# First attention: scores issued in pairs with one wait each, and the group's output copied out of PSUM by VectorE instead of ScalarE

### What is the reference?

```python
Q = (x @ Wq.T).reshape(b, s, H, D)          # H = 32, D = 8, s = 512
K = (x @ Wk.T).reshape(b, s, KVH, D)        # KVH = 8
V = (x @ Wv.T).reshape(b, s, KVH, D)
Q = _apply_rope(Q, cos, sin)
K = _apply_rope(K, cos, sin)
K = jnp.repeat(K, rep, axis=2)
V = jnp.repeat(V, rep, axis=2)
scores = jnp.einsum('bqhd,bkhd->bhqk', Q, K) / math.sqrt(D)
probs = jax.nn.softmax(scores, axis=-1)
out = jnp.einsum('bhqk,bkhd->bqhd', probs, V).reshape(b, s, H * D)
return out @ Wo.T
```

### What does the change do?

The PE program gets a helper `pair`, which waits once and issues two score matmuls. Each pair now stands ahead of the maxima unit that it used to follow, and the third score of a step no longer goes out before the wait for the fourth. The copy `ps_o` to `o` moves from ScalarE (after the exponentials of kt = 0) to VectorE, where it stands between the reductions m = 0 and m = 1.

```diff
+                    def pair(ready, n, u, kt, i):
+                        exp_done(*ready)
+                        score(n, u, kt, i)
+                        score(n, u, kt, i + 1)
+
+                    pair((n, 0, 3), n, u, 1, 0)
                     ahead_maximum(0)
-                    exp_done(n, 0, 2)
-                    score(n, u, 1, 0)
-                    exp_done(n, 0, 3)
-                    score(n, u, 1, 1)
+                    pair((n, 1, 0), n, u, 1, 2)
                     ahead_maximum(1)
-                    score(n, u, 1, 2)
-                    exp_done(n, 1, 0)
-                    score(n, u, 1, 3)
                     values(n, u, 0)
                     if follow:
                         exp_done(n, 1, 1)
                         turn(n + 1, u1)
 
+                    pair((n, 1, 3), n, u, 2, 0)
                     ahead_maximum(2)
-                    exp_done(n, 1, 2)
-                    score(n, u, 2, 0)
-                    exp_done(n, 1, 3)
-                    score(n, u, 2, 1)
-                    ahead_maximum(3)
                     if follow:
                         pe.wait_ge(s_turned, n + 2)
-                    score(n, u, 2, 2)
-                    exp_done(n, 2, 0)
-                    score(n, u, 2, 3)
+                    pair((n, 2, 0), n, u, 2, 2)
+                    ahead_maximum(3)
                     values(n, u, 1)
 
+                    pair((n, 2, 2), n, u, 3, 0)
                     ahead_maximum(4)
-                    ...
+                    pair((n, 3, 0), n, u, 3, 2)
                     ahead_maximum(5)
-                    ...
                     values(n, u, 2)
 
+                    if follow:
+                        pe.wait_ge(s_shift[u1], 32 * (i + (u + 1) // SLOTN) + 32)
+                        pair((n, 3, 2), n + 1, u1, 0, 0)
                     ahead_maximum(6)
                     if follow:
-                        ...
+                        pair((n + 1, 0, 0), n + 1, u1, 0, 2)
                     ahead_maximum(7)
-                    ...
                     values(n, u, 3)
@@ scalar
-                        if kt == 0 and not first:
-                            keep_output(n - 1, (u + 1) % 2)
@@ vector
+                def keep_output(n, w):
+                    dve.wait_ge(s_pv, QT * n + QT)
+                    dve.wait_ge(s_ofree, n + 1)
+                    dve.tensor_copy(o[w][:, :], ps_o[:, :]).then_inc(s_o, 1)
+
+                def group(n, w, first):
+                    for m in range(PAIRS):
+                        maximum(n, w, m)
+                        if m == 0 and not first:
+                            keep_output(n - LAG - 1, (w + 1) % 2)
```

More of the change, by code:

```diff
@@ L945, in group @@
                         turn(n + 1, u1)
+                    pair((n, 1, 3), n, u, 2, 0)
                     ahead_maximum(2)
-                    exp_done(n, 1, 2)
-                    score(n, u, 2, 0)
-                    exp_done(n, 1, 3)
-                    score(n, u, 2, 1)
-                    ahead_maximum(3)
                     if follow:
                         pe.wait_ge(s_turned, n + 2)
-                    score(n, u, 2, 2)
-                    exp_done(n, 2, 0)
-                    score(n, u, 2, 3)
+                    pair((n, 2, 0), n, u, 2, 2)
+                    ahead_maximum(3)
                     values(n, u, 1)
+                    pair((n, 2, 2), n, u, 3, 0)
                     ahead_maximum(4)
[L961 to L964, removed]
+                    pair((n, 3, 0), n, u, 3, 2)
                     ahead_maximum(5)
[L966 to L969, removed]
                     values(n, u, 2)
+                    if follow:
+                        pe.wait_ge(s_shift[u1], 32 * (i + (u + 1) // SLOTN) + 32)
+                        pair((n, 3, 2), n + 1, u1, 0, 0)
                     ahead_maximum(6)
                     if follow:
[L974 to L978, removed]
-                    ahead_maximum(7)
[L980 to L984, removed]
+                        pair((n + 1, 0, 0), n + 1, u1, 0, 2)
+                    ahead_maximum(7)
                     values(n, u, 3)
@@ L1014, in keep_turned @@
                     act.copy(turned[w][:, :], ps_s[1][0:COLS, 0:P]).then_inc(s_turned, 1)
[L1016 to L1019, removed]
                 def group(i, u, first, last):
@@ L1029, in group @@
                                            ACT.Exp, scale=SCALE).then_inc(s_prob, 1)
-                        if kt == 0 and not first:
-                            keep_output(n - 1, (u + 1) % 2)
                         if kt == 1 and not last:
                             keep_turned(n + 1, (u + 1) % 2)
-                act.sem_inc(s_o, 1)
                 keep_turned(0, 0)
@@ L1043, in _, with maximum @@
                     group(NG // SLOTN - 1, u, False, u + 1 == SLOTN)
-                keep_output(NG - 1, (NG - 1) % 2)
             @block.vector
             def _(dve):
+                def maximum(n, w, m):
+                    dve.wait_ge(s_unit, PAIRS * n + m + 1)
+                    dve.tensor_reduce(top[w][:, :, m:m + 1], ps_m[m % RING][:, :, :], AX.X, ALU.max).then_inc(s_top, 1)
+                def keep_output(n, w):
[7 more added lines that the diff above has]
+                            keep_output(n - LAG - 1, (w + 1) % 2)
                 dve.sem_inc(s_top, RING)
-                with dve.Fori(0, NG // 2) as i:
+                dve.sem_inc(s_o, 1)
+                for n in range(LAG + 2):
+                    group(n, n % 2, n < LAG + 1)
+                with dve.Fori(2, NG // 2) as i:
                     for w in range(2):
[L1051 to L1054, removed]
+                        group(2 * i + w, w, False)
+                for n in range(NG - LAG - 1, NG):
+                    keep_output(n, n % 2)
 def phase_attend1(k, ins, qs, ks, vs, shift, oscr):
```

### What did one profiled run look like?

The page is one execution under the profiler, slowest core; times in us unless marked ns, Lnnn a source line. Parts: engine busy times, 40 slices in busy tenths (PEclk is TensorE's granted clock), DMA queues, the critical chain, the costliest instruction groups (busy, mean ns, idle before and its releaser), DMA issues. The chain is left out here.

```text
span 3235.8 us, 50323 instructions
## 1 busy us (share of the span) xinstructions
PE 2528.5 (78%) x15808; PEld 1515.7 (47%) x15808; DVE 1738.5 (54%) x1954; ACT 1269.9 (39%) x2237; POOL 780.8 (24%) x1017
## 2 busy tenths in 40 slices
PE   6847888888877899977636554576799799999971
PEld 4321222222214677722215443443576688888861
DVE  3638888888855333378837600145333454544534
ACT  1215888888870344322310043403444233333320
POOL 1330101010101222211210000000470555555546
PEclk9977999999997899988868777888899899999995
DMA  3331111111112000011158577540020221112114
GB/s 131 117 114 50 60 58 59 58 58 60 57 58 94 1 0 0 1 42 43 35 76 95 68 111 110 102 172 31 32 101 1 86 67 64 62 65 84 44 44 142
DMA packets 157402, 214.59 MB, mean 66 GB/s; under 512 B 26040, under 2 KB 111960, under 8 KB 154200
## 3 DMA queue, kind: packets, MB, share of 16 engines
q1 hardware_dynamic: 151152, 196.33, 24.2%
q0 software_dynamic: 6144, 16.79, 1.6%
HBM read 122.73 MB, written 89.52 MB: 66 GB/s over the span
## 5 line engine op out<-in xcount | busy, mean ns | idle before, releaser
L1054 DVE TENSOR_REDUCE att_top<-att_ps_m 128x2 f32<-128x1024 f32 x512 | 603.1, 1221 | 126.2 <-PE att_ps_m L891 126.2
L1028 ACT ACTIVATE att_prob<-att_ps_s 128x512 f32<-128x512 f32 x1024 | 528.6, 603 | 108.5 <-PE att_ps_s L907 108.4
L907 PE MATMUL att_ps_s<-att_qx,att_kx 51*128 51x512 bf16 x1024 | 294.4, 383 | 78.9 <-ACT att_prob L1028 78.9
L2052 POOL TENSOR_TENSOR exp_hid_low<-exp_hid,exp_hid_high 128x256 fp32r<-128x256 f32 x320 | 244.5, 786 | 289.2 <-DVE exp_hid_high L2082 289.2
L918 PE MATMUL att_ps_o<-att_prob,att_v 128*32 128x512 f32 x2048 | 274.5, 608 | 0.1
L891 PE MATMUL att_ps_m<-att_kx,att_qx 48*128 48x512 bf16 x1024 | 202.2, 392 | 34.6 <-DMA att_v<-v_rows 27.6
L2082 DVE CAST exp_hid_high<-exp_hid 128x256 fp32r<-128x256 f32 x320 | 121.6, 380 | 185.9 <-ACT exp_hid L2026 184.5
L125 PE MATMUL exp_ps_h<-exp_x_low,exp_w_high 128*128 128x256 f32 x640 | 199.2, 311 | 2.6 <-POOL exp_w_low L2046 2.6
L907 PEld LDWEIGHTS att_ps_s<-att_qx,att_kx 51*128 51x128 bf16 x1024 | 78.9, 95 | 244.8 <-ACT att_prob L1028 210.7
L2026 ACT ACTIVATE exp_hid<-exp_ps_h,exp_b 128x256 f32<-128x256 f32 x320 | 151.8, 474 | 106.2 <-PE exp_ps_h L127 106.2
L125 PE MATMUL exp_ps_y<-exp_w_low,exp_hid_high 128*128 128x256 f32 x640 | 189.7, 296 | 0.0
(11 more groups left out here) (265 smaller groups left out, 5506.8 us busy)
## 6 DMA issues: line engine op xcount, KB each, us to landing
o_rows<-att_o SPq DMA_DIRECT2D x96, 256.0 KB, 2.1
q_parts<-prj_parts SPq DMA_DIRECT2D x144, 128.0 KB
exp_w<-in_exp_w SPq DMA_DIRECT2D x16, 1024.0 KB
att_qx<-q_parts SPq DMA_DIRECT2D x128, 96.0 KB
max_qx<-q_parts SPq DMA_DIRECT2D x48, 256.0 KB
att_qx<-q_parts SPq DMA_DIRECT2D x48, 256.0 KB
expert_rows<-row_zero SPq DMA_DIRECT2D x42, 256.0 KB, 3.0
exp_rows<-expert_rows SPq DMA_DIRECT2D x42, 256.0 KB
```

Of the source, the lines that this page charges most:

```text
L907: pe.matmul(ps_s[bank(kt, i)][:, :], kx[u][lo:lo + ROWS_S, kt * P:(kt + 1) * P], qx[u][lo:lo + ROWS_S, jj, :], start=True, stop=True).then ...
L1028: act.activation(prob[:, kt % 2, HEADS[h], :], ps_s[bank(kt, h)][:, :], ACT.Exp, scale=SCALE).then_inc(s_prob, 1)
L1054: dve.tensor_reduce(top[w][:, :, m:m + 1], ps_m[m % RING][:, :, :], AX.X, ALU.max).then_inc(s_top, 1)
L2052: pool.tensor_tensor(hid2[v][1][:, f, :], hid[f % KEEP][:, :], hid2[v][0][:, f, :].bitcast(FP32), ALU.subtract).then_inc(s_hid_low, 1)
```

### What were the times without the change?

| | |
|---|---|
| median of 3 runs | 3228.93 us (3226.75 to 3234.03) |
| the profiled execution | 3237.58 us, span 3235.8 us |
| mean granted clock of TensorE in it | 0.895 |
| stage of the change | about 265 to 960 us of the span |
| in 265 to 960 us, busy | PE 615.89, DVE 586.75, ACT 576.79, POOL 66.06 us of 695 |
| granted clock in that stretch | 0.99 |
| output copies of ScalarE there (`att_o<-att_ps_o`) | 63, 36.9 us in all |

### What was predicted before the run?

The prediction took each step as bound by a ring of waits, no engine full. 3229 us, plus 57 for the product waiting on VectorE's copy, minus 5 for the pairs, gave 3281; it predicted 3278 us, range 3248 to 3300.

### What happened to the run time?

New time over old: 1.0188, so slower.

| | before | after |
|---|---|---|
| median of 4 runs each | 3230.78 us | 3290.3 us |
| ratio, 95% interval | | 1.0188 (1.0172 to 1.0204) |
| span of the profiled execution | 3235.8 us | 3290.1 us |
| first to last start of an exponential in the stage | 692.4 us | 750.4 us |
| granted clock of TensorE in the stage | 0.99 | 1.00 |

The kernel is 59.5 us slower. The stage of the change alone has grown by 58.0 us (264.7 to 1015.1 instead of 265.8 to 958.2), so the rest of the program accounts for no more than a few us. The granted clock is as high as before, so the clock was not the cause.

A forecast was written before the change was run, and what follows sets the result against it.

The forecast's parts named there:

- the wait which the prediction named: A group's first values product waits for VectorE's output copy, whose PSUM tile it overwrites; 0.9 us a group, 57 us.
- VectorE's order: VectorE works in order, so the output copy stands behind the reduction m = 0, which ends at 1.83 us.
- The size of that wait: Product start moves from 1.58 to near 2.6 us, next pair from 2.79 to 3.69; 0.9 us, 63 times, 57 us.
- the undisturbed step: In two of four steps the next pair waits for the step's last exponential: 2.79 us without a copy wait.
- the turn: On TensorE after the values product: product ends at 3.62 us, the turn and next pair follow at 3.69.
- That nothing gives it back: Following steps are the same chain of waits, so the 0.9 us lost once a group is not recovered.
- a ring: Each step is a closed chain of waits with no engine full, about 2.69 us before the change.
- The pairs: the step that missed: Issuing scores in pairs on TensorE brings a group to 10.74 us, 0.1 less; 5 us saved in the stage.
- The mis-sized term: Gap between a step's last maxima unit and its values product on TensorE, taken as 0.22 us.
- ScalarE's copy: Output copy on ScalarE before the change: done well ahead of the product, so freeing ScalarE of it gains nothing.
- The prediction's own rival: Copy or reduction comes earlier, product never waits, pairs save 0.3 us a group: about 3210 us; faster given 0.09.

### Why was the prediction right?

**The main cause.** A step is the work for one key tile (four scores as two pairs, two maxima units, one values product); a group has four, and 63 groups have an output of a group before to wait for. Moving the copy of a group's output from ScalarE to VectorE, and there behind the first of a group's eight reductions, makes TensorE wait once a group. The first values product of the next group overwrites the PSUM tile that is copied. That is the wait which the prediction named. In the changed kernel the first pair of scores of the step is issued at 608.97, the maxima unit at 609.20, its reduction starts at 609.62, the copy at 610.77, and the product at 611.50, 2.53 us after the pair. With the copy one place ahead of that reduction, and everything else equal, the product starts 1.61 us after the pair and the kernel takes 3234.9 us, ratio to the kernel before 1.0009 (0.9997 to 1.0022), instead of 3290.3 us, ratio 1.0188. So the place of one instruction in VectorE's order is all of the loss that can be measured: the step in which the output is copied takes 3.70 us instead of 2.79, and 0.91 us, 63 times, are 57 us; the two kernels differ by 55.4 us.

**The size of that wait.** The prediction put the product at 2.6 us after the pair, and the loss at 0.9 us a group and 57 us. The trace shows 2.53 and 0.91. It had the copy at 0.69 us from one of the same shape in another stage; it took 0.68. That the loss agrees to 0.01 us is in part luck, since small misses cancel. The prediction moved the product by 1.02 us (1.58 to 2.6), and it moved by 0.92 (1.61 to 2.53). It had the undisturbed step at 2.79 us because the next pair would wait for the last exponential; the step did take 2.79, but because product and turn came to an end only then (1.61, and 1.00 for the product and 0.18 for the turn). And it had the turn at 0.07 (3.62 to 3.69), where the changed kernel shows 0.17. The Trainium skill, "VectorE: DVE Perf Modes", section "The TRN2 errata — SBUF-src ops pay a fixed extra latency per instruction", gives `120 + FD/Accel` cycles at 0.96 GHz for PSUM to SBUF on VectorE and `172 + FD/Accel` at 1.2 GHz on ScalarE, where FD is the number of columns. By these, with Accel taken as 1, 512 columns are an estimated 0.66 and 0.57 us. The traces agree nearly: 0.68 and 0.585.

**VectorE's order.** All of this rests on VectorE not taking the copy, whose data were complete when the last product ended (607.95 + 1.07 = 609.02), before a reduction that became ready later. The trace shows it idle for 0.34 us up to 609.62, and only then the reduction and the copy. The Trainium skill, "PSUM — Partial Sum Buffer", section "Engine vs sequencer instructions", calls the queues of ScalarE, VectorE and GpSimd strict FIFO; the trace agrees.

**That nothing gives it back.** The prediction called a step a ring, a closed chain of waits from scores to exponential to freed bank to product to the next scores, and said that the following steps are the same ring and do not catch up. The next steps of the changed kernel last 2.69, 2.69 and 2.72 us, as with the copy placed first.

**The pairs: the step that missed.** The prediction had the new order of the scores save 0.1 us a group, 5 us in all, with the group at 10.74 us where no copy is waited for. It is 10.88 (the changed kernel with the copy first), 0.04 more than the 10.84 before: the pairs gave nothing. The mis-sized term is the gap between the last maxima unit and the product, which the prediction took as 0.22, the gap between two bf16 instructions. It is 0.31 (616.74 to 617.05), and the trace before had shown 0.32 between a score and the product (601.80 to 602.12). So two steps took 2.69 and not 2.58, while one of the other two took 2.72 and not 2.79. The sum was 57 - 5 = 52 us; measured were 59.5. From the first to the last exponential the stage took 692.4 us before, 694.6 with the pairs and the copy first, 750.4 with the copy behind the reduction: 2.2 us where the prediction had -5, and 55.8 where it had 57. What the pairs did is plain in the timelines: a maxima unit of 0.22 us moved from ahead of the step's first score to behind its last, and both places lie on the same ring. The four steps of a group last 2.69, 2.69, 2.72 and 2.79 us with the pairs and the copy first, and 2.69, 2.68, 2.78 and 2.69 before.

**ScalarE's copy.** The prediction called it off the ring. In the order of before that held: the exponential behind the copy started 0.42 us after its score was issued (606.03 to 606.45), no later than elsewhere. With the pairs it does not: with TensorE's new order alone, and the copy still on ScalarE, the kernel took 3240.46 us, ratio 1.0033 (1.0016 to 1.005). There the first exponential started 0.59 us after its score was issued, held back by the copy, and the second pair came 1.24 us after the first, instead of 1.08. That is 0.16 us, 63 times, or 10 us, as much as this kernel is slower than the one before (9.9 us). It is no part of the loss of the changed kernel, where ScalarE has no such copy. The copy alone on VectorE, with the scores in their old order, took 3276.88 us, ratio 1.0147 (1.013 to 1.0164), 46.3 us more than before. With the pairs on top of it the loss is 59.5: they put the maxima unit behind two scores, so VectorE's reduction and copy start later, and the product waits 0.84 us and not 0.63.

**The rivals.** The prediction's own rival was that the copy comes early enough, the product never waits, and the pairs alone bring about 3210 us. With the copy ahead of the reduction the product did not wait, and the kernel took 3234.9 us: no gain from the pairs. The loss is not that of the pairs by themselves, as the two runs above show, and not VectorE's load: with the copy placed first VectorE did the same work, was busy 367 of 400 us, and there was no measurable loss; in the changed kernel it was busy 342 of 400.

### What carries over to other kernels?

When work moves to another engine, ask first what stands ahead of it in that engine's order and when that becomes ready, and only then how busy the engine is. A copy that frees a buffer for the critical engine belongs ahead of the instruction that waits for something new; one place cost 55 us of 3235 here, 1.7%, and the engine's busy share pointed the wrong way. Where a program is a ring of waits, ask whether an instruction leaves the ring or only changes its place on it: here the maxima unit changed its place, and that saved nothing. And after each reordering look again at what had been hidden, as ScalarE's copy was before the pairs.

### What did the runs show of the hardware beyond what was expected?

With the copy one reduction later still, TensorE stopped for 1.97 us before one product in each group, and its granted clock was at its lower level, 1.2 GHz, for much of the stage: 0.50 over 606 to 625 us, and 0.67 as the mean over 400 to 800 us. A product of eight matmuls took 1.93 us instead of 1.06, and the kernel 3570.52 us instead of an estimated 3367 by the longer wait alone (one more reduction of 1.22 us, 63 times, on top of 3290.3). In the changed kernel the engine stopped for 0.84 us at the same place, and the granted clock over its stage was 1.00, 2.4 GHz. The two kernels differ only in the place of the copy. The Trainium skill, "TensorE: Matmul & The Clock Gate", section "Part 1: The HAM clock gate (the "warmup" mystery)", says that "the default state is throttled, and activity releases the throttle"; the traces agree in that products took 1.06 us up to the one that follows the stop, at 634.32, and 1.93 from 637.61 on, and that the clock was high again for a while under work (0.93 over 625 to 637 us). Here the second reduction of waiting cost far more than the first: 280 us against 55.4.
